# Four later modulation groups of an AdaLN block, each as four column tiles of TensorE

**Trace summary.** How to read it: one execution, slowest core, us unless ns; L and a number is a source line. 1 busy time by engine, 2 the same in 40 slices (tenths; PEclk the granted TensorE clock), 3 DMA queues, 4 the chain that set the end, 5 groups by cost and what they waited for, 6 DMA issues and landing times.

```text
span 2685.7 us, 35293 instructions
## 1 busy us (share of the span) xinstructions
PE 2647.8 (99%) x11608; PEld 2170.1 (81%) x11608; DVE 1807.3 (67%) x2968; ACT 1119.4 (42%) x1829; POOL 688.5 (26%) x506
## 2 busy tenths in 40 slices
PE   8999999999999999998999999999999999999998
PEld 4788888888888888877778888888888888888887
DVE  7999999999999999988644454444545354445541
ACT  6677677776677777765311111111111111111111
POOL 0221122222221122222422222222222222223221
PEclk9999999999999999999999999999999999999999
DMA  6111111111111111134221221112120212122110
GB/s 238 31 48 47 36 35 38 45 34 46 47 47 47 27 38 44 38 95 126 75 63 16 62 58 52 39 39 62 47 62 16 62 51 59 17 61 61 48 31 16
DMA packets 321231, 141.33 MB, mean 53 GB/s; under 512 B 268592, under 2 KB 268720, under 8 KB 321200
## 3 DMA queue, kind: packets, MB, share of 16 engines
q1 hardware_dynamic: 321200, 140.93, 19.1%
HBM read 74.82 MB, written 33.57 MB: 40 GB/s over the span
## 4 chain that ended last, share of the span: by engine, by line
PE 92%; DVE 4%; DMA 1%; ACT 1%; SPq 1%; issue 1%; POOL 0%; ACTq 0%; DVEq 0%
PE ps L63 30%; PE ps L65 30%; PE ps L64 30%; DVE w_lo L1015 1%; PE ps L155 1%; DVE mixed_in L1010 0%; DMA f_gate_rows<-gate_cols 0%; SPq L413 0%; SPq L1553 0%; DVE w_lo L148 0%; ACT w_hi L658 0%; DMA wmod_y<-in_wmod 0%; ACT w_hi L142 0%; DVE square_normed L1091 0%; DVE g_sig L1097 0%
## 5 line engine op out<-in xcount | busy, mean ns | idle before, releaser
L1772 POOL TENSOR_TENSOR hid_lo<-hid,hid_hi 128x512 fp32r<-128x512 f32 x256 | 377.6, 1475 | 973.2 <-DVE hid_hi L1719 973.2
L63 PE MATMUL ps<-w_hi 128*128 128x512 f32 x1536 | 600.0, 391 | 17.3 <-DVE x2t L1033 5.9
L1638 ACT ACTIVATE hid<-ps,b 128x512 f32<-128x512 f32 x256 | 176.1, 688 | 1036.9 <-PE ps L65 1036.7
L64 PE MATMUL ps<-w_lo,w_hi 128*128 128x512 f32 x1536 | 598.4, 390 | 0.0
L65 PE MATMUL ps<-w_hi,w_lo 128*128 128x512 f32 x1536 | 598.2, 389 | 0.0
L1719 DVE CAST hid_hi<-hid 128x512 fp32r<-128x512 f32 x256 | 109.2, 427 | 724.4 <-PE ps L65 599.6
L63 PE MATMUL ps<-w_hi,hid_hi 128*128 128x512 f32 x1024 | 399.2, 390 | 2.9 <-POOL hid_lo L1772 2.9
L63 PE MATMUL ps<-h_hi,w_hi 128*128 128x512 f32 x1024 | 398.9, 390 | 2.5 <-DVE h_lo L1263 1.3
L64 PE MATMUL ps<-w_lo,hid_hi 128*128 128x512 f32 x1024 | 398.9, 390 | 0.0
L65 PE MATMUL ps<-w_hi,hid_lo 128*128 128x512 f32 x1024 | 398.8, 389 | 0.0
L64 PE MATMUL ps<-h_lo,w_hi 128*128 128x512 f32 x1024 | 398.4, 389 | 0.0
(11 more groups left out here) (116 smaller groups left out, 3345.3 us busy)
## 6 DMA issues: line engine op xcount, KB each, us to landing
x2t<-in_x SPq DMA_DIRECT2D x31, 1024.0 KB, 5.2
o<-o_stage SPq DMA_DIRECT2D x64, 256.0 KB, 2.0
x2t<-turned SPq DMA_DIRECT2D x240, 64.0 KB, 2.3
xn<-o SPq DMA_DIRECT2D x15, 1024.0 KB, 6.3
xn<-hT SPq DMA_DIRECT2D x240, 64.0 KB, 2.2
out<-x2t SPq DMA_DIRECT2D x15, 1024.0 KB, 8.0
w_raw<-in_W SPq DMA_DIRECT2D x8, 1024.0 KB, 5.9
wmod_y<-in_wmod SPq DMA_DIRECT2D x4, 512.0 KB, 5.8
```

Of the source, the lines that this page charges most:

```text
L63: pe.matmul(acc, a_hi, b_hi, start=first, stop=False)
L64: pe.matmul(acc, a_hi, b_lo, start=False, stop=False)
L1638: act.activation(hid[:, j % 2], up_bank[j % 2], ACT.Relu, bias=b1[:, j:j + 1])\
L1772: pool.tensor_tensor(hid_lo[:, j % 2], hid[:, j % 2], hid_hi[:, j % 2].bitcast(F32), ALU.subtract).then_inc(hid_lo_set, 1)
```

**Starting point.**

| what | value |
|---|---|
| measured time, median of 3 | 2691.05 us (2689.17 to 2691.8) |
| the profiled execution: its time, its span | 2687.76 us, 2685.7 us |
| TensorE busy | 2647.8 us, 99% |
| VectorE busy | 1807.3 us, 67% (9 tenths of nearly every slice of the attention half) |
| ScalarE busy | 1119.4 us, 42% |
| GpSimd busy | 688.5 us, 26% |
| chain that ended last | PE 92%, DVE 4%, the rest DMA, ACT and issue |
| the same chain from 92.59 to 132.75 us | VectorE, ScalarE and issue alone |
| granted clock of TensorE | 0.997 of full speed |

**Task.**

```python
mod = (silu(c) @ wmod).reshape(2, 6, 1, -1)
sa, ca, ga, sb, cb, gb = (mod[:, q] for q in range(6))
ga, gb = (sign(g) * maximum(abs(g), 0.25) for g in (ga, gb))   # sign(0) = 1
h = layernorm(x) * (1 + ca) + sa
# attention: xx = previous token - h; six projections (h + xx * mix_m) @ W_m.T
#   r, decay, k, v, alpha, g;  u = alpha * k * v;  state = state * decay + u  (scan over tokens)
#   group norm of r * state over 16 heads, times g, then @ W_out.T + b_out
x = x + ga * attention(h)
h = layernorm(x) * (1 + cb) + sb
x = x + gb * (relu(h @ W1 + b1) @ W2 + b2)
```

**Modification.** Each of the four products of a later group writes sums of its own, into its own 32 partitions of the PSUM bank (a column tile of TensorE, 128 rows by 32 columns), instead of all four adding up in 2 partitions. For that `silu` is widened from 2 to 32 columns, with zeros in the other 30. ScalarE copies 128 x 512 instead of 2 x 512. The turn is no transpose any more but a product with a constant [128, 2] of ones and zeros, `select`, which adds the four partial sums while it turns them. `select` is loaded with the late constants, and GpSimd clears `silu` first.

```diff
-def modulation_rows(pe, rows, wmod_group, silu, done):
+def modulation_tiles(pe, rows, wmod_group, silu, done):
     for k in range(KC):
-        last = pe.matmul(rows, silu[:, k, :], wmod_group[:, k, :], start=k == 0, stop=k == KC - 1)
+        tile = slice(k * GROUP, (k + 1) * GROUP)
+        last = pe.matmul(rows[tile], silu[:, k, :], wmod_group[:, k, :], start=True, stop=True,
+                         tile_position=(0, k * GROUP))
     last.then_inc(done, 1)
+
+def tiles_to_columns(pe, columns, rows, select, batches, done):
+    for c in range(KC):
+        last = pe.matmul(columns[:, c * batches:(c + 1) * batches], rows[:, c * P:(c + 1) * P], select,
+                         start=True, stop=True)
+    last.then_inc(done, 1)
...
+    select = sb("select", [P, batches])
-    later_row = sb("later_row", [batches, D])
+    later_row = sb("later_row", [P, D])
...
-        for tile, source in [(gn_wb, gn), (keep, keep_in), (b1, b1_in), (bias, b_out)]:
+        for tile, source in [(gn_wb, gn), (keep, keep_in), (b1, b1_in), (bias, b_out),
+                             (select, select_in)]:
             sp.dma_start(tile[:], source).then_inc(late_const_in, 16)
...
-                    last = pe.matmul(mod_rows[q], silu[:, k, :], wmod_y[:, q, k, :],
+                    last = pe.matmul(mod_rows[q], silu[:, k, 0:batches], wmod_y[:, q, k, :],
...
         def later_rows(n):
-            modulation_rows(pe, aux(0)[0:batches], wmod_tile[later_source[n]], silu, later_done)
+            modulation_tiles(pe, aux(0), wmod_tile[later_source[n]], silu, later_done)
         def turn_later(n):
+            if n == 0:
+                pe.wait_ge(late_const_in, 5 * 16)
             pe.wait_ge(later_row_set, n + 1)
             if n == 1:
                 pe.wait_ge(gate_step, 1)
-            modulation_columns(pe, later_columns[n], later_row, ident, batches, later_turned)
+            tiles_to_columns(pe, later_columns[n], later_row, select[:], batches, later_turned)
...
-            act.activation(later_row[:], aux(0)[0:batches], ACT.Copy).then_inc(later_row_set, 1)
+            act.activation(later_row[:], aux(0), ACT.Copy).then_inc(later_row_set, 1)
...
+        dve.wait_ge(const_set, 1)
-        dve.tensor_tensor(silu[:], cT[:], sig[:], ALU.mult).then_inc(silu_ready, 1)
+        dve.tensor_tensor(silu[:, :, 0:batches], cT[:], sig[:], ALU.mult).then_inc(silu_ready, 1)
...
+        pool.memset(silu[:], 0.0).then_inc(const_set, 1)
...
-        silu = ctx.enter_context(nc.sbuf_tensor("silu", [P, KC, batches], F32))
+        silu = ctx.enter_context(nc.sbuf_tensor("silu", [P, KC, GROUP], F32))
...
+    arrays["select"] = np.tile(np.eye(GROUP), (P // GROUP, 1))[:, 0:batches]
```

More of the change, by code:

```diff
@@ L192, in attention @@
 def attention(nc, ctx, x, o_out, gate_dram, mixes, w_proj, w_out, b_out, gn, cT_in, wmod, w1_view,
-              b1_in, w2_view, b2, silu, modulation, hT, identity, keep_in, batches, seq):
+              b1_in, w2_view, b2, silu, modulation, hT, identity, select_in, keep_in, batches, seq):
     tokens = x.shape[0]
@@ L853, in scalar @@
         act.wait_ge(mix_in, 16)
-        act.wait_ge(const_set, 5)
+        act.wait_ge(const_set, 6)
         for c in range(KC + 1):
@@ L862, in scalar @@
         scale_prev(0, KC + 1)
-        act.wait_ge(late_const_in, 4 * 16)
+        act.wait_ge(late_const_in, 5 * 16)
         first_body()
@@ L962, in attention_gate @@
             gate_columns(dve, gate, raw, later_columns[0], gate_step, 0)
-            dve.wait_ge(late_const_in, 4 * 16)
+            dve.wait_ge(late_const_in, 5 * 16)
             dve.wait_ge(gate_step, GATE_STEPS)
@@ L1236, in vector @@
         layer_norm_moments(0)
-        dve.wait_ge(const_set, 5)
+        dve.wait_ge(const_set, 6)
         layer_norm(0)
@@ L1424, in gpsimd @@
         pool.memset(hT[:, :, 0:1], 0.0).then_inc(const_set, 1)
-        pool.wait_ge(const_set, 5)
+        pool.wait_ge(const_set, 6)
         layer_norm_rstd(0)
@@ L1808, in build @@
             a["W2"].rearrange("(j p) n -> p j n", p=P), a["b2"], silu, modulation, hT,
-            a["identity"], a["keep"], batches, seq)
+            a["identity"], a["select"], a["keep"], batches, seq)
         feeding = feed_forward(nc, ctx, shared, a["x"].rearrange(flat), o, a["out"].rearrange(flat),
```

**Effect.** Slower: a run takes 1.4% more time than it did.

The kernel after takes 2729.8 us (2728.65 to 2731.64), the one before 2691.34 us. The ratio is 1.0145, with a 95% interval of 1.0131 to 1.016. The forecast was 2688.1 us.

The account below looks back on a forecast made before the run. In block 0 TensorE leads the chain until VectorE takes over at 92.59 us. Groups 0 to 3 offer 2 to 7 us, cut by VectorE's idle time to about 3 us: 2688.1 us, range 2684.8 to 2692.5 us.

Parts of the forecast that it names:

- one small transfer more: Loading of the new constant at the start, forecast as off the path together with the wider clearing.
- The sum: Block 0: groups 0 to 3 offer 2 to 7 us, cut at about 3.2 us, so about 3 us less.
- The rival named: Later groups of block 0: strips don't overlap, groups stay at 3.6 us, turns add 0.5 to 0.7 us each; about 2693.5 us.
- only neighbours overlap: A later group's four products: strips overlap only with neighbours, five of eight passes remain in a row, 2.2 us.
- the full overlap: A later group's four products: all strips overlap fully, two passes remain in a row, 0.9 us.
- The turn: Turn into columns after each later group: a real float32 product, two passes per chunk, 0.5 to 0.7 us more than 0.41.
- The cut: Block 0: earlier TensorE helps only as far as VectorE idles between 70 and 93 us, about 3.2 us.
- three waits: VectorE idle times between 70 and 93 us caused by TensorE: 0.67, 0.76 and 1.75 us, 3.2 us together.
- Group 0: First later group, before the second projection: only 0.2 to 0.3 us counts, as VectorE splits the next piece at 38.84 us.

**Why the prediction was wrong.**

**The main cause: a tile of 32 bytes moved the operands of 6912 products out of step.** The new constant `select` was laid out between the weights and the activations. With only an unused tile of that size put there, and not one instruction changed, the kernel before rose from 2689.7 to 2734.1 us. With the whole change and `select` moved behind the large tiles it took 2685.5 us, against 2689.7 us before. Each product that takes one operand from the weights and one from an activation tile then followed the one before it after 0.2333 us instead of 0.2267 us, and 6912 x 6.7 ns is 46 us.

**The step that failed** is that the effects were looked for only in block 0, with the new tile counted as "one small transfer more", off the path. The sum had no term for where tiles lie, though TensorE is busy for 99% of the time and any change of its pace is multiplied by some 11,500 products. The runs showed 6.7 ns more on 6912 of them: the unused tile alone cost 44.4 us. The range, down to 2684.8 and up to 2692.5 us, covered only what the edited lines could do.

**The rival named was the wrong one.** The way to the slow side was said to be that the column tiles don't overlap, 2693.5 us. They do: four products (eight passes) in column tiles took 1.06 us instead of 3.60 us, 3.4 times as fast. That is better than the assumption that only neighbours overlap (2.2 us), and near the full overlap (0.9 us). Four of the eight passes of group 0 start within 20 ns of each other, from 32.519 to 32.539 us, and the other four from 32.972 to 32.992 us. In the kernel before the eight passes of the group, all in the same columns, start 0.43 us after one another.

**The turn was sized right.** It was to cost 0.5 to 0.7 us more, an estimate for which the prediction named no row, and took 0.95 us instead of 0.41 us, 0.54 us more. Its row counts eight passes (x8) where the four transposes had four (x4).

**The cut was right in kind and 1 us too small.** Of some 8 us that TensorE is spared (4 x 2.54 us less 4 x 0.54 us), about 3 us were to reach the end, because VectorE had idled for 0.67, 0.76 and 1.75 us before its own stretch of the chain. These waits vanished. With the layout put right the change gained 4.2 us. The forecast had counted three waits, 3.2 us. The next split had waited too:

```profile
93.25 0.69 DVE L1015 TENSOR_TENSOR w_lo<-mixed_in,w_hi 128x512 fp32r<-128x512 f32 x1 [0.58 <-ACT w_hi L658]
```

That makes 3.8 us. In the trace of the kernel after, the first product of block 0 also began 0.2 us sooner (at 20.24 instead of 20.44 us), together 4.0 us of the 4.3 us that it leads by at the end of the block. With the layout put right that start was only 0.07 us sooner (20.37 us), and the lead was 4.2 us; the rest wasn't traced to a single wait.

**Group 0 gave nothing, where 0.2 to 0.3 us were forecast.** TensorE spent 2.5 us less on it and then idled for 2.12 us, until VectorE had the low part of the next piece. It took up the projection 0.55 us sooner than before (35.70 instead of 36.25 us), but for 3 us at 0.51 of full speed, and came to the first turn 0.84 us later than before (48.25 instead of 47.41 us). The forecast had no term for that fall of the clock; the chain ran through ScalarE there, so the time doesn't show it.

**Why the distance matters is not settled.** The kernel before has its weights and activations at a multiple of 512 bytes from each other. With an unused tile of 32 bytes between them it took 44.4 us more, and with 64 bytes there the changed kernel took 2722.5 us instead of 2685.5 us; unused tiles of 256 and 512 bytes cost nothing (2689.5 and 2690.5 us). The load of the next stationary operand (PEld) runs beside the product in flight, and is busy for 81% of the span of the kernel before while TensorE's products are busy for 99%:

```profile
1700.28 0.39 PE L63 MATMUL ps<-w_hi,hid_hi 128*128 128x512 f32 x1
1700.29 0.19 PEld L64 LDWEIGHTS ps<-w_lo,hid_hi 128*128 128x128 f32 x1
1700.51 0.39 PE L64 MATMUL ps<-w_lo,hid_hi 128*128 128x512 f32 x1
```

A clash between these two reads is a guess that fits in part. In the trace of the kernel after, the last product of a projection has both of its own operands in the weight tiles, but the load beside it is that of `y_hi`, and the next product starts after 0.235 us in all 15 cases. Yet where a feed-forward product streams the weights and the load beside it is from the weights too, the next one also starts late, after 0.2358 us on average of 220. So the mechanism stays open; no run tested whether the accesses of other engines take part in it.

**What to carry to other kernels.**

In a kernel bound by TensorE, a tile that is added or widened between the operands of products can change the pace of all of them, as 32 bytes made 6912 products 6.7 ns slower here: keep the two operands of a product a multiple of 256 bytes apart, as 256 and 512 bytes cost nothing here, and put small tiles behind all large ones. If a small edit moves the time far more than the edited lines could, compare the pace of untouched products in the two traces first, and then run the old kernel with nothing but the new tile in it. Judge the edit itself only with the layout put back: the column tiles were worth 4.2 us here, hidden under a loss ten times that.

**What was not expected of the hardware.**

- The spacing of the feed-forward products changed with the distance between their operands: 0.2267 us where it was a multiple of 512 bytes (kernel before) or 256 bytes off one (unused tile of 256 bytes), 0.2333 us where it was 32 bytes off (kernel after), with the granted clock at 1.00 in all three from 1450 to 1500 us.
- TensorE's granted clock fell right behind an idle time of 2.12 us after group 0. Busy time of TensorE by stretch in the kernel after (busy us and number, granted clock, DMA share, GB/s):

```profile
32.00:36.00 4.00, 1.88 (x12) 0.94 1.04 389
36.00:39.00 3.00, 3.00 (x8) 0.51 1.05 388
39.00:45.00 6.00, 6.00 (x28) 1.00 1.04 385
```

For 3 us the engine ran at 0.51 of full speed and started 8 products, where the kernel before started 13. It cost nothing visible at the end, as ScalarE led the chain there. The clock fell once more, to 0.55 from 107.5 to 111 us, behind an idle time of 1.83 us. It stayed at 1.00 behind the longer one of 2.21 us before 128.43 us, so the length of an idle time alone doesn't decide it.
